# Key squares written to SBUF as their own event, and key and value tiles in another order

## What was changed

The squares become an event of their own, `s`, placed at or after its K in the order. They write into `kn` (SBUF, where GpSimd later puts the normed tile) instead of the key bank, and so wait until the tile before has been turned out of `kn`. TensorE's next K waits for the bias add in place of the squares. The lists are laid out anew: from part 1 on the first key tile comes at step 46 instead of 50, six key tiles instead of five are placed within the steps, and the first part has a late list of its own. GpSimd's code for K stays where it was.

```diff
-    early = {47: "C0", 48: "C1", 49: "C2", 50: "K0", 52: "K1", 54: "X0 K2", 56: "V0 C3 X1", 57: "K3", 58: "V1 C4 X2",
-             60: "V2 C5 X3", 61: "K4"}
+    early = {43: "C0", 44: "C1", 46: "K0 C2", 47: "s0", 49: "K1", 50: "X0 s1", 52: "K2", 53: "X1 s2", 56: "V0 C3 X2",
+             57: "V1 C4", 58: "K3", 59: "V2 s3 C5", 60: "K4 X3 s4", 62: "K5 X4 s5"}
-    first = ("C0 M0 C1 K0 M1 K1 C2 V0 X0 L0 V1 X1 N0 K2 w0 D0 V2 C3 G0 X2 w1 G1 w2 K3 G2 Y0 C4 G3 Y1 w3 G4 Y2 G5 Y3 "
-             "C5 G6 Y4 G7 Y5 K4 Y6 V3 Y7 X3 I0")
+    first = ("C0 M0 C1 K0 s0 M1 K1 C2 V0 X0 s1 L0 V1 N0 K2 X1 s2 w0 D0 V2 C3 G0 X2 w1 G1 w2 K3 s3 G2 Y0 C4 G3 Y1 w3 G4 "
+             "Y2 G5 Y3 C5 G6 Y4 G7 Y5 K4 Y6 V3 Y7 X3 s4 I0")
-    late = ("C6 K5 X4 S0 V4 C7 K6 X5 S1 V5 K7 X6 S2 V6 S3 X7 V7 S4 E0 S5 E1 S6 E2 S7 E3 S8 S9 S10 S11 T0 H0 A0 "
-            "S12 T1 H1 B0 S13")
+    late_first = ("C6 K5 X4 s5 S0 S1 V4 C7 K6 X5 s6 S2 V5 K7 X6 s7 S3 V6 X7 S4 S5 V7 S6 E0 S7 E1 S8 S9 E2 S10 E3 S11 "
+                  "T0 H0 A0 S12 T1 H1 B0 S13")
+    late = ("V3 C6 S0 S1 K6 X5 s6 V4 C7 S2 K7 X6 s7 V5 S3 V6 X7 S4 S5 V7 S6 E0 S7 E1 S8 S9 E2 S10 E3 S11 "
+            "T0 H0 A0 S12 T1 H1 B0 S13")
...
-        if part >= 1:
-            add(part, "V3")
-        add(part, late)
+        add(part, late if part >= 1 else late_first)
...
                     if part * ET + i >= 1:
-                        pe.wait_ge(ssq_done, part * ET + i)
+                        pe.wait_ge(kb_done, part * ET + i)
                     project(part * ET + i, ps_k, 0, k_ps)
...
                     nc.vector.tensor_tensor(kb[:, :], ps_k[:, :], bk_sb[:, :], ALU.add).then_inc(kb_done, 1)
+                elif what == "s":
+                    tile = part * ET + i
                     dve.wait_ge(kb_done, tile + 1)
                     if tile >= 1:
                         dve.wait_ge(var_done, tile)
+                        dve.wait_ge(kT_ps, tile)
                     for g in range(NKV):
                         head = kb[:, g * HD:(g + 1) * HD]
                         last = nc.vector.tensor_tensor_reduce(
-                            out=ps_k[:, g * HD:(g + 1) * HD], in0=head, in1=head, scale=1.0, scalar=0.0, op0=ALU.mult,
+                            out=kn[:, g * HD:(g + 1) * HD], in0=head, in1=head, scale=1.0, scalar=0.0, op0=ALU.mult,
                             op1=ALU.add, accum_out=ssq[:, g:g + 1])
```

More of the change, by code:

```diff
@@ L658, in _ @@
                     if i < QT:
-                        pe.wait_ge(ssq_done, PARTS * ET)
+                        pe.wait_ge(kb_done, PARTS * ET)
                         for waited in v_free:
```

## The computation

```python
# per batch entry: x (256, 512), context (4096, 512), 16 query heads, 4 key heads of 128
q = rmsnorm_per_head(layernorm(x) @ Wq + bq, qn_w)
k = rmsnorm_per_head(context @ Wk + bk, kn_w)   # each key head serves 4 query heads
v = context @ Wv + bv
scores = q @ k.T / sqrt(128) + mask
x = x + softmax(scores) @ v @ Wo
```

## Where the time went without the edit

| What | us |
|---|---|
| median of the timed runs | 920.7 |
| the profiled execution's own time | 917.88 |
| its span on the slowest core | 916.1 |
| TensorE matmuls busy | 860.1 |
| VectorE busy | 673.8 |
| ScalarE busy | 514.2 |
| GpSimd busy | 383.5 |
| key projection idle until the squares, whole kernel | 9.6 |
| scores idle until the final maximum, whole kernel | 10.4 |

### Profiler output for the unedited kernel

The page is one execution under the profiler, slowest core; times in us unless marked ns, Lnnn a source line. Parts: engine busy times, 40 slices in busy tenths (PEclk is TensorE's granted clock), DMA queues, the critical chain, the costliest instruction groups (busy, mean ns, idle before and its releaser), DMA issues. The chain is left out here.

```text
span 916.1 us, 15439 instructions; the slowest of 8 cores (909.6 to 916.1 us)
## 1 busy us (share of the span) xinstructions
PE 860.1 (94%) x5070; PEld 678.1 (74%) x5070; DVE 673.8 (74%) x1600; ACT 514.2 (56%) x1064; POOL 383.5 (42%) x475
## 2 busy tenths in 40 slices
PE   7979999998999999998999999989999999999897
PEld 6757687776777777776776777767767778768785
DVE  4765689998775899998667999986669777753333
ACT  3454368777442788875426777854258556631412
POOL 1456125665762365666631665666422001010012
PEclk9999999999999999999999999999999999999999
DMA  8625122224120222233211222242012221130730
GB/s 231 206 78 187 35 70 70 75 96 127 50 64 11 72 97 70 76 79 119 56 36 64 68 94 75 70 139 58 24 46 72 86 69 47 36 127 1 206 118 7
DMA packets 42208, 75.88 MB, mean 83 GB/s; under 512 B 4560, under 2 KB 16848, under 8 KB 41104
## 3 DMA queue, kind: packets, MB, share of 16 engines
q1 hardware_dynamic: 42128, 74.89, 26.4%
HBM read 64.26 MB, written 10.62 MB: 82 GB/s over the span
## 5 line engine op out<-in xcount | busy, mean ns | idle before, releaser
L796 ACT CAST x_pT_hi<-x_ps_pT 128x512 fp32r<-128x512 f32 x256 | 149.4, 584 | 135.1 <-PE x_ps_oT L629 123.9
L604 PE MATMUL x_ps_s<-x_kT_hi,x_q 128*128 128x512 f32 x512 | 209.2, 414 | 13.1 <-DVE x_max_new L961 10.4
L976 DVE TENSOR_TENSOR x_pT_lo<-x_ps_pT,x_pT_hi 128x512 fp32r<-128x512 f32 x256 | 175.5, 687 | 47.2 <-ACT x_pT_hi L796 45.3
L617 PE MATMUL x_ps_pT<-all_ident,all_p 128*128 128x128 f32 x1024 | 153.9, 273 | 4.9 <-DVE x_pT_lo L976 4.9
L617 PEld LDWEIGHTS x_ps_pT<-all_ident,all_p 128*128 128x128 f32 x1024 | 126.0, 141 | 39.2 <-DVE x_pT_lo L976 9.0
L781 ACT ACTIVATE all_p<-all_p,x_max_new 128x1024 f32<-128x1024 f32 x128 | 147.5, 1153 | 5.9 <-DVE x_max_new L961 5.7
L604 PEld LDWEIGHTS x_ps_s<-x_kT_hi,x_q 128*128 128x128 f32 x512 | 96.1, 188 | 49.0 <-DVE x_max_new L961 14.5
L629 PE MATMUL x_ps_oT<-x_pT_hi,x_v_hi 128*128 128x512 f32 x256 | 121.6, 475 | 1.0 <-ACT x_oT L802 1.0
L961 DVE CUSTOM_DVE_ANT_0 all_p<-x_ps_s,all_mask,x_max_mid 128x512 f32<-128x512 f32 x128 | 94.6, 744 | 14.4 <-PE x_ps_s L604 14.0
L961 DVE CUSTOM_DVE_ANT_0 all_p<-x_ps_s,all_mask,x_max_old 128x512 f32<-128x512 f32 x128 | 94.7, 744 | 9.7 <-DMA all_mask<-in_mask 5.2
L629 PE MATMUL x_ps_oT<-x_pT_lo,x_v_hi 128*128 128x512 f32 x256 | 101.1, 395 | 0.0
(11 more groups left out here) (223 smaller groups left out, 1741.9 us busy)
## 6 DMA issues: line engine op xcount, KB each, us to landing
x_q<-q_dram SPq DMA_DIRECT2D x30, 512.0 KB, 3.7
all_tw<-in_ffn_w SPq DMA_DIRECT2D x48, 256.0 KB, 2.6
x_c_in<-in_context SPq DMA_DIRECT2D x32, 256.0 KB, 3.2
ternary_dram<-x_trT SPq DMA_DIRECT2D x48, 128.0 KB, 1.8
all_p<-in_Wq SPq DMA_DIRECT2D x4, 1024.0 KB, 18.2
q_dram<-x_q SPq DMA_DIRECT2D x8, 512.0 KB, 3.0
all_mask<-in_mask SPq DMA_DIRECT2D x8, 512.0 KB, 7.0
x_c_in<-in_Wo SPq DMA_DIRECT2D x8, 512.0 KB, 3.6
```

The source lines that it names most:

```text
L604: last = nc.tensor.matmul(ps_s[n % 2][:, :], q[:, unit % 2, a, r * P:(r + 1) * P], b[:, u // QT, c * BANK:(c + 1) * BANK], start=(k == 0), ...
L617: last = nc.tensor.transpose(ps_pT[n % 2][:, r * P:(r + 1) * P], p[:, u % 2, r, e * P:(e + 1) * P], ident[:, :])
L796: nc.scalar.copy(pT_hi[:, n % 2, :], ps_pT[n % 2][:, :]).then_inc(pT_hi_done, 1)
L976: nc.vector.tensor_tensor(pT_lo[:, n % 2, :], ps_pT[n % 2][:, :], f32(pT_hi[:, n % 2, :]), ALU.subtract).then_inc(pT_lo_done, 1)
```

## A guess before measuring

The prediction took TensorE to bound the kernel, busy 860.1 of 916.1 us. Savings of 11 us (bank 7 and 1, scores 3) less 3 us for early key tiles gave 8 to 9 us less: 912 us, range 905 to 918 us.

## On the chip

The kernel now needs 4.2% more time.

The changed kernel takes 1.0424 times as long as the kernel before, with an interval of 1.0379 to 1.0469: 958.4 and 958.8 us against a median of 919.33 us. The prediction said 912 us.

What follows compares the result with a forecast made beforehand.

Steps and rivals of the forecast that it cites:

- the freed key bank: Key projections' wait for the previous tile's squares: freeing the bank after the bias add saves 7 us at boundaries, perhaps 1 us in the first part.
- nothing for the squares themselves, whose count and size stay: Squares of the key tiles, moved to SBUF: no time charged for them, as their count and size stay.
- alternating them with value tiles should save about 1 us a boundary: Scores waiting 2.0 us for the maxima at a boundary: alternating scores with value tiles saves about 1 us each, 3 us in all.
- 1 us a boundary: First key tiles four steps earlier, while scores run and VectorE is busy: a charge of 1 us a boundary, 3 us.
- The strongest way to the other side: GpSimd waits for later squares, stalling VectorE and TensorE 4 us a boundary: about 925 us; slower by over 0.5% given 0.07.

## Looking back

### Why the prediction was wrong

**The main cause.** The change put each key tile's squares late in VectorE's order, behind work on the tile before, and placed the tiles where nothing covered the waits. The changed kernel took 958.6 us. With the squares put back directly behind their bias add, into a small scratch instead of the normed tile's buffer, it took 941.0 us. With the first key and value tiles put back to their old steps as well, it took 921.5 us. So 17.6 us are the late squares, and 19.5 us the new placing of the first tiles. The old order with only the early freeing of the key bank took 912.2 us. From 920.5 us for the kernel before, timed beside that run, the steps are: -8.3 us by the freed bank, +9.3 us by the rest of the lists (921.5 - 912.2), +19.5 us by the tiles' placing, +17.6 us by the squares: 38.1 us. Timed side by side, the changed kernel was 39.2 us slower (958.6 against 919.3 us).

**Right: the bank.** The prediction gave the freed key bank 7 us at the boundaries and 1 us in the first part. Alone, in the old order, it is worth 8.3 us. That this run comes to the 912 us of the forecast is no merit of the rest: its two other terms, 3 us saved at the scores and 3 us charged for the early tiles, cancelled, and both were wrong. Nor does the bank's gain belong to any order: with the new lists the kernel took 939.9 us with the squares in the bank and 941.0 us with them in the scratch. TensorE waited 3.6 us for the squares in the bank, but its idle time was the same without that wait, 73.7 us instead of 74.1, since other waits took its place.

**Wrong: "nothing for the squares themselves, whose count and size stay".** The squares' cost was read as VectorE time, and that did stay, but they also moved to a new buffer and a new place. Before, they came right behind the bias add (0.03 to 0.04 us after it). Since they now write into the buffer of the normed tile, they were placed behind the turn of the tile before, and in VectorE's order behind the store of that turn's low half: 2.1 us after the bias add on average, 6.3 us at most. Their start, GpSimd's steps of the norm and the turn came one behind the other, 8.4 us from one key tile's turn to the next in the trace, where the list left TensorE less work than that. The turns waited 17.6 us for the normed tile; with the squares back behind the bias add, in a scratch, 1.9 us. The buffer itself was never what the squares waited for last: the turn that frees it had ended at least 1.26 us before each of them. An earlier place with the same buffer was not tried.

**Missed: the clock.** No term was given to it. After a stretch in which TensorE worked 3.23 of 6 us, the granted clock averaged 0.72 in the next 6 us, and TensorE was busy 872.1 us instead of 860.1 us for the same 5070 instructions. The Trainium skill ("TensorE: Matmul & The Clock Gate", Part 1) says that the throttled clock is the default state and that activity releases it; this trace agrees, with 0.94 in the boundary stretch against 1.00 before. In the run with the squares put back into a scratch, where the long waits are gone, busy time falls to 863.8 us. In a run that removed other waits but kept those for the normed tile it stays at 871.7 us. So by the busy times some 8 of the 17.6 us are the clock; no run held the clock up by itself.

**Wrong: "alternating them with value tiles should save about 1 us a boundary".** The scores' wait for the final maxima did fall, from 10.4 to 7.5 us in the whole kernel. But the value tiles that now stand between scores had covered other chains. A context split stood directly ahead of the key projection that needs it, or with nothing but scores between (7.8 us of waits instead of 1.3), and the last turn of a part directly ahead of the first score that needs it (6.1 us, where there was none). With three value projections of each later part moved back, and one of the first, the changed kernel took 945.0 us, 13.6 us less. With the first tiles at their old steps and the squares in a scratch, the alternating lists took 921.5 us and the old ones 912.2 us: a loss of 9.3 us in place of the 3 us saved.

**Undersized: "1 us a boundary" for the earlier first tiles.** The kernel got 19.5 us faster when they were put back, some 6 us a boundary. VectorE's load was not the way that the waits show: the turns of the output share a bank with the turns of the keys, and with the early tiles they waited 9.1 us for it; the values waited 2.8 us for the bank of the ternary turns; and with key tile 5 gone from the late list the context split lost its cover (6.3 us). The last of these can be had back without moving the early tiles: with the squares in a scratch and the value projections moved back the kernel took 930.6 us instead of 941.0; the context's wait and the scores' 6.1 us were gone, and the 9.1 us at the output's turns stayed.

**The strongest way to the other side** was near: it had GpSimd waiting for the later squares, and GpSimd's wait for them grew from 103.4 to 153.5 us. But the price was paid by the key tiles' own norms. The wait for the bank of the ternary turns was 2.8 us with the late squares and with the squares put back. And at 925 us this rival left out the order and the clock.

What stays open: the 9.3 us between the old order with the scratch (912.2 us) and the run with the old early tiles but the new first and late lists (921.5 us). Waits of the scores and of a turn for the turned keys, 5.6 and 2.3 us, are seen there; no run took them out.

### What to carry to other kernels

When a buffer is freed early by sending unused output elsewhere, ask behind which work that other place makes it stand: a scratch of 512 bytes won 8.3 us in the old order, and the next stage's buffer, with the later place that came with it, lost 17.6 us in the new one. When work is moved in a hand-made order, list for each moved piece the chain that it covered, not only the wait that it is to fill; here 13.6 us hung on the places of a few value projections. Change the buffer and the order in two runs, since the gain of the one can vanish in the other.

### What the runs showed of the hardware

- A square of one head was a little cheaper with its output in SBUF than in PSUM: 286 ns instead of 329 ns (median), and 82 ns instead of 140 ns for reading out the sum.
- Beside GpSimd's elementwise work single squares took up to 1.23 us in the kernel before, with their output in the bank, and up to 1.24 us in the changed kernel, with it in the normed tile's buffer. The Trainium skill ("GPSIMD Engine Reference", the table of specifications) says that VectorE instructions with two SBUF inputs contend with GpSimd; these figures agree, since the squares read both inputs from SBUF wherever they write.
- Gaps of different length in TensorE's work were followed by a lower granted clock. After one of 5.70 us it was 0.50 for 6 us, and after one of 2.81 us, with a shorter one of 0.73 us ahead of it, it averaged 0.72 for 6 us. Behind a wait of 1.86 us, 296 to 299 us ran at 0.51:

```profile
290.00:296.00 6.00, 4.13 (x17) 3.07 (x16) 3.38 (x13) 1.10 (x2) 2.25 (x3) 0.96 0.14 42
296.00:299.00 3.00, 3.00 (x11) 2.35 (x9) 0.57 (x1) 0.00 (x0) 0.00 (x0) 0.51 0.01 3
```
